# A recurrent network with two mixtures of experts: single interleaved VectorE elements, and down products eight groups behind

### What is the reference?

```python
# one recurrent layer, four times, each on a normalised h with a residual sum
z, xBC, dt = split(h @ Wi)
xs, Bm, Cm = split(silu(cb + sum(xp[:, k:k+L, :] * cw[:, k] for k in range(4))))
dt = softplus(dt + dtb)
hs = hs * exp(dt * A) + (dt * xs) * Bm          # scan over time, 8 heads of 32
y  = einsum(hs, Cm) + D * xs
h  = h + rmsnorm(y * silu(z), gw) @ Wo
# mixture: shared expert plus the best 2 of 16 routed experts, by softmax of x @ router
out = shared(x) + sum_e coeff[:, e] * ((silu(x @ gate[e]) * (x @ up[e])) @ down[e])
# x = x + gate_vector * block(layernorm(x) * (1 + scale) + shift), four times
```

### Which lines change?

In the layers the lists of TensorE, ScalarE and VectorE get a new order. Each tap, each softplus instruction and each part of the decay split is an element of its own, with its own semaphore in place of the chain, and others stand between them. In the mixtures the down product of group k stands behind the gate and up products of group k + 8, with ten buffers in place of three; the coefficient product stands seven groups behind the first product. Only the first unit is normalised ahead of the start; routing goes in batches of one, one and two units in place of two and two, from inside the loop; and a load of coefficients is waited for by pairs of groups in place of halves. The warm-up is three products of 512 columns in place of ten of 128. A helper `warm` is defined in the layers and not called.

```diff
 # TensorE, layers
             xproj(n + 1, 0)
             cTr(n + 1)
-            S(n)
+            xproj(n + 1, 1)
             decay(8 * n + 1)
             decay(8 * n + 2)
-            xproj(n + 1, 1)
+            S(n)
             decay(8 * n + 3)
+            Einter(n)
             hT(n + 2)
             y(8 * n + 0)
-            Einter(n)
+            decay(8 * n + 4)
             dt(n + 2)
...
 # ScalarE, layers
+            Btok_copy(n)
             Gs_copy(n)
             tap(n + 1, 0)
+            E(8 * n + 0)
+            tap(n + 1, 1)
             E(8 * n + 1)
+            E(8 * n + 2)
             Scopy(n)
-            tap(n + 1, 1)
-            E(8 * n + 2)
+            Eint(n)
+            hnT_copy(n + 2)
...
 # VectorE, layers
-            normal(n + 2)
-            gate(n - 1)
-            cT_copy(n + 1)
-            taps(n + 1, 0)
+            taps(n + 1, 0, 2)
+            taps(n + 1, 1, 1)
+            taps(n + 1, 0, 3)
             M(8 * n + 0)
-            taps(n + 1, 1)
+            taps(n + 1, 1, 2)
+            taps(n + 1, 1, 3)
             M(8 * n + 1)
             dt_bias_add(n + 2)
+            M(8 * n + 2)
             start_next(n + 3)
-            M(8 * n + 2)
-            taps(n + 1, 2)
             yinter(n)
+            taps(n + 1, 2, 1)
+            softplus(n + 2, 0)
+            taps(n + 1, 2, 2)
             finish_b(n - 2)
+            taps(n + 1, 2, 3)
+            softplus(n + 2, 1)
+            softplus(n + 2, 2)
             M(8 * n + 3)
+            softplus(n + 2, 3)
             meansq(n - 1)
+            softplus(n + 2, 4)
+            softplus(n + 2, 5)
+            softplus(n + 2, 6)
             M(8 * n + 4)
+            softplus(n + 2, 7)
+            softplus(n + 2, 8)
             M(8 * n + 5)
-            softplus(n + 2)
+            softplus(n + 2, 9)
             residual(n - 1)
+            softplus(n + 2, 10)
             dtx_(n + 1, 0)
             M(8 * n + 6)
+            dtx_(n + 1, 1)
+            split_b(n + 2, 0)
             M(8 * n + 7)
-            dtx_(n + 1, 1)
             finish_a(n - 1)
-            split_b(n + 2)
+            split_b(n + 2, 1)
+            normal(n + 3)
+            split_b(n + 2, 2)
+            gate(n)
+            cT_copy(n + 2)
+            taps(n + 2, 0, 1)
 # mixtures
-    BUFS, WARM = 3, 10
-    HALF = CHUNKS // 2
-    BATCHES = (slice(0, HALF), slice(HALF, CHUNKS))
+    N = UNITS * G
+    LAG, WARM = 8, 3
+    BUFS = LAG + 2
+    BATCHES = ((0,), (1,), (2, 3))
+    TURN_AT, LOGITS_AT = {1: 2, 2: 4, 3: 6}, (1, 6, 11)
...
 # mixtures, TensorE
         turned(0)
-        turned(1)
-        logits(0)
-        logits(1)
-        gate_up(0)
-        gate_up(1)
-        for k in range(UNITS * G):
...
+        for k in range(N + LAG):
+            if k < N:
+                gate_up(k)
+            if k >= LAG:
+                down(k - LAG)
+            for u in range(1, UNITS):
+                if k == TURN_AT[u]:
+                    turned(u)
+            for b, units in enumerate(BATCHES):
+                at = k - LOGITS_AT[b]
+                if at == 0:
+                    logits(b)
+                if 0 <= at - 4 < len(units):
+                    coefficients(units[at - 4])
...
 # mixtures, VectorE
-        route(0)
-        places(0)
-        weights(0)
-        for k in range(UNITS * G):
-            mix(k)
...
+        for k in range(N + LAG):
+            if k < N:
+                product(k)
+            if k >= LAG - 1 and k - LAG + 1 < N:
+                mix(k - LAG + 1)
+            done = k - LAG
+            if done >= G and done % G == 0:
+                add(done // G - 1)
+            for b, units in enumerate(BATCHES):
+                at = k - LOGITS_AT[b]
+                if at == 0:
+                    route(b)
+                elif at == 1:
+                    places(b)
+                elif at == 2:
+                    weights(b)
```

More of the change, by code:

```diff
@@ L108, in __init__ @@
         self.s_w2, self.s_out = sem("s_w2"), sem("s_out")
+        self.s_var, self.s_mod, self.s_rows, self.s_add = (sem(f"moe_{n}") for n in "var mod rows add".split())
 def mamba(nc, ctx, bank, shared, x, W_in, conv_w, conv_b, dt_bias, A_log, D, gate_norm_w, W_out, block_norm_w,
@@ L200, in mamba @@
     s_M, s_y, s_h, s_Gm = sem("s_M"), sem("s_y"), sem("s_h"), sem("s_Gm")
-    s_yt, s_yo, s_g, s_gsq, s_ssq, s_ms2, s_rs2, s_fin, s_finr = (
-        sem(f"s_{n}") for n in "yt yo g gsq ssq ms2 rs2 fin finr".split())
+    s_yt, s_yo, s_g, s_gsq, s_ms2, s_rs2, s_fin, s_finr = (
+        sem(f"s_{n}") for n in "yt yo g gsq ms2 rs2 fin finr".split())
     dchS, dchG = sem("dchS"), sem("dchG")
+    s_sp, s_cp1, s_tap = sem("s_sp"), sem("s_cp1"), [sem(f"s_tap{g}") for g in range(3)]
     def layer(m):
@@ L767, in sumsq, with warm @@
             ins.then_inc(pm_w, 1)
+        def warm(n):
+            if not there(n):
+                return
+            pe.matmul(PM[:, 2 * P:3 * P], ident[:], ident[:], start=True, stop=True)
         def sumturn(n):
@@ L780, in _ @@
             cTr(n + 1)
-            S(n)
+            xproj(n + 1, 1)
             decay(8 * n + 1)
             decay(8 * n + 2)
-            xproj(n + 1, 1)
+            S(n)
             decay(8 * n + 3)
+            Einter(n)
             hT(n + 2)
             y(8 * n + 0)
-            Einter(n)
+            decay(8 * n + 4)
             dt(n + 2)
+            decay(8 * n + 5)
             xproj(n + 1, 2)
-            decay(8 * n + 4)
             inter(n)
+            decay(8 * n + 6)
             y(8 * n + 1)
-            decay(8 * n + 5)
+            sumsq(n - 1)
             y(8 * n + 2)
-            sumsq(n - 1)
-            decay(8 * n + 6)
+            zproj(n + 1, 0)
             sumturn(n - 1)
-            zproj(n + 1, 0)
             outp(n - 1)
+            decay(8 * n + 7)
             zproj(n + 1, 1)
             y(8 * n + 3)
+            y(8 * n + 4)
             xturn(n + 1, 0)
-            decay(8 * n + 7)
-            y(8 * n + 4)
             xturn(n + 1, 1)
+            decay(8 * n + 8)
+            y(8 * n + 5)
             cum(n + 2)
             xproj(n + 2, 3)
-            y(8 * n + 5)
             y(8 * n + 6)
+            bturn(n + 1)
             y(8 * n + 7)
-            bturn(n + 1)
-            decay(8 * n + 8)
             G(n + 1)
@@ L1012, in _ @@
         for n in range(FIRST, STEPS + 1):
+            Btok_copy(n)
             Gs_copy(n)
             tap(n + 1, 0)
+            E(8 * n + 0)
+            tap(n + 1, 1)
             E(8 * n + 1)
+            E(8 * n + 2)
             Scopy(n)
-            tap(n + 1, 1)
-            E(8 * n + 2)
+            Eint(n)
+            hnT_copy(n + 2)
             E(8 * n + 3)
-            hnT_copy(n + 2)
-            Eint(n)
+            E(8 * n + 4)
+            square(n - 1)
             tap(n + 1, 2)
-            square(n - 1)
-            E(8 * n + 4)
+            expv(n + 2)
             E(8 * n + 5)
-            expv(n + 2)
             sums_copy(n - 1)
             E(8 * n + 6)
-            zsilu(n + 1, 0)
             silu(n + 1, 3)
@@ L1033, in _ @@
             silu(n + 1, 2)
+            zsilu(n + 1, 0)
             zsilu(n + 1, 1)
@@ L1038, in _ @@
             tap(n + 2, 3)
-            Btok_copy(n + 1)
-            E(8 * n + 8)
             if n == -2:
@@ L1131, in dt_bias_add, with softplus @@
             V.scalar_tensor_tensor(va[1][:], va[0][:], -1.0, va[0][:], ALU.mult, ALU.max).then_inc(s_v, 1)
-        def softplus(m):
+        def softplus(m, k):
             if not there(m):
                 return
[L1137 to L1152, removed]
@@ L1154, in split_b @@
-        def split_b(m):
+            e, r, s, s2, p = va[2][:], va[3][:], va[4][:], va[5][:], va[6][:]
+            if k == 0:
+                v.wait_ge(s_e, m + 1)
+                need(v, s_cp, m)
+                V.tensor_scalar(r, e, 0.5, 1.0, ALU.mult, ALU.add).then_inc(s_sp, 1)
+                return
+            v.wait_ge(s_sp, 10 * m + k)
+            if k == 1:
+                V.reciprocal(r, r).then_inc(s_sp, 1)
+            elif k == 2:
+                V.tensor_tensor(s, e, r, ALU.mult).then_inc(s_sp, 1)
+            elif k == 3:
+                V.tensor_tensor(s2, s, s, ALU.mult).then_inc(s_sp, 1)
+            elif k == 4:
+                V.tensor_scalar(p, s2, LOG1P[3], None, ALU.mult).then_inc(s_sp, 1)
+            elif k < 8:
+                V.scalar_tensor_tensor(p, p, LOG1P[7 - k], s2, ALU.add, ALU.mult).then_inc(s_sp, 1)
+            elif k == 8:
+                V.scalar_tensor_tensor(p, p, 1.0, s, ALU.add, ALU.mult).then_inc(s_sp, 1)
+            elif k == 9:
+                need(v, pm_w, TURN_M["cum", m - 1] + 1 if m else 0)
+                V.scalar_tensor_tensor(dts[m % 2][:].rearrange("p c h -> p (c h)"), va[0][:], 0.0, p,
+                                       ALU.max, ALU.add).then_inc(s_sp, 1)
+            else:
+                V.scalar_tensor_tensor(by_head(av[:]), dts[m % 2][:], -1.0,
```

(151 more changed lines are left out.)

### What did one profiled run look like?

How to read it: one execution, slowest core, us unless ns; L and a number is a source line. 1 busy time by engine, 2 the same in 40 slices (tenths; PEclk the granted TensorE clock), 3 DMA queues, 4 the chain that set the end, 5 groups by cost and what they waited for, 6 DMA issues and landing times. The chain is left out here.

```text
span 876.7 us, 15814 instructions
## 1 busy us (share of the span) xinstructions
PE 719.4 (82%) x5477; PEld 451.7 (52%) x5477; DVE 607.1 (69%) x1504; ACT 482.8 (55%) x953; POOL 317.5 (36%) x407
## 2 busy tenths in 40 slices
PE   3277699898988988999745599997889898878887
PEld 3245355555555555555425356654455555545555
DVE  1666888899998989889984355665566666634455
ACT  2166788888888888887631222221455665543321
POOL 2527565555665555555553600024303020004000
PEclk8589999999999999999985799998799999997899
DMA  5301020000010000000000233300000000000222
GB/s 134 147 2 27 7 47 17 6 2 3 17 30 8 2 3 3 2 1 2 3 1 0 90 107 100 96 1 1 0 3 1 1 2 1 1 2 21 79 64 85
DMA packets 33337, 24.56 MB, mean 28 GB/s; under 512 B 17469, under 2 KB 25178, under 8 KB 33258
## 3 DMA queue, kind: packets, MB, share of 16 engines
q1 hardware_dynamic: 30746, 22.75, 9.1%
q10 hardware_dynamic: 2512, 0.79, 0.4%
HBM read 19.73 MB, written 1.31 MB: 24 GB/s over the span
## 5 line engine op out<-in xcount | busy, mean ns | idle before, releaser
L601 PE MATMUL bank<-hnT,wi_all 128*128 128x512 f32 x192 | 119.5, 709 | 20.4 <-DVE cv L1186 9.0
L2128 DVE TENSOR_REDUCE mx<-bank 128x2 f32<-128x512 f32 x128 | 83.8, 687 | 56.7 <-PE bank L1988 56.7
L1186 DVE SCALAR_TENSOR_TENSOR cv<-bank,par,cv 128x510 f32<-128x510 f32 x144 | 107.1, 744 | 15.5 <-ACT cv L908 11.9
L1216 DVE SCALAR_TENSOR_TENSOR eb<-eb,Gs 128x512 f32<-128x512 f32 x128 | 99.1, 796 | 7.3 <-POOL Gs L420 4.5
L2081 ACT ACTIVATE Pt<-bank 128x512 f32<-128x512 f32 x128 | 69.5, 595 | 52.6 <-PE bank L2002 52.5
L1988 PE MATMUL bank<-km,q 32*128 32x256 f32 x512 | 77.6, 420 | 21.0 <-ACT Pt L2081 14.0
L1596 ACT ACTIVATE f_sg<-bank 128x512 f32<-128x512 f32 x56 | 33.5, 598 | 103.1 <-PE bank L1524 99.8
L993 ACT ACTIVATE eb<-bank 128x512 f32<-128x512 f32 x128 | 74.6, 598 | 18.3 <-PE bank L722 17.0
L1533 PEld LDWEIGHTS bank<-moe_down,f_it 128*128 128x128 f32 x448 | 58.9, 198 | 40.5 <-DVE f_it L1688 24.6
L1682 DVE TENSOR_TENSOR f_it<-f_sg,bank 128x512 f32<-128x512 f32 x56 | 38.4, 685 | 59.3 <-PE bank L1524 47.8
L453 POOL TENSOR_TENSOR cv<-cv,prod 128x255 f32<-128x255 f32 (+2 forms) x96 | 73.9, 789 | 8.1 <-ACT cv L908 5.5
(11 more groups left out here) (238 smaller groups left out, 1467.0 us busy)
## 6 DMA issues: line engine op xcount, KB each, us to landing
f_cb<-f_rows SPq DMA_DIRECT2D x64, 128.0 KB, 3.0
f_cb<-f_rows SPq DMA_DIRECT2D x64, 64.0 KB, 2.1
cdiag<-negsel SPq DMA_DIRECT2D x8, 256.0 KB, 2.5
cdiag<-cTs SPq DMA_DIRECT2D x128, 3.0 KB
wi_all<-in_W_in SPq DMA_DIRECT2D x1, 1164.0 KB, 9.9
x_tok<-in_x SPq DMA_DIRECT2D x4, 256.0 KB, 14.6
out_x<-x_tok SPq DMA_DIRECT2D x4, 256.0 KB, 2.4
wo_all<-in_W_out SPq DMA_DIRECT2D x1, 512.0 KB, 7.9
```

The costliest lines, as they stand in the source:

```text
L601: pe.matmul(bk[:], wi_all[:, layer(m), off:off + P], hnT[m % 2][:], start=True, stop=True).then_inc(w, 1)
L1186: ins = V.scalar_tensor_tensor(acc[:, :, s:], src[:, :, :SEQ - s], par[:, layer(m), j:j + 1], acc[:, :, s:], ALU.mult, ALU.add)
L1216: V.scalar_tensor_tensor(e[:], e[:], 1.0, Gs[n % 2][:, i // 2, None, :].to_broadcast([P, 4, CHUNK]), ALU.min, ALU.mult).then_inc(s_M, 1)
L2128: V.tensor_reduce(mx[s][:, :, col], PN[H % NB][:].rearrange("p (c t) -> p c t", c=2), AX.X, ALU.max).then_inc(n_r[H % NB], 1)
```

### How long did it take before?

| | before |
|---|---|
| median of 3 runs | 876.62 us |
| profiled execution | 878.47 us, span 876.7 us |
| TensorE (PE) busy | 719.4 us, 82% |
| VectorE (DVE) busy | 607.1 us, 69% |
| ScalarE (ACT) busy | 482.8 us, 55% |
| GpSimd (POOL) busy | 317.5 us, 36% |
| mean granted TensorE clock | 0.905 of full |

### What happened to the run time?

Change in run time: -3.2%.

The changed kernel takes 848.66 us (median of 4 runs, 844.23 to 852.15) against 876.18 us of the kernel before on the same chip: a ratio of 0.968, interval 0.963 to 0.973.

The account below looks back on a forecast made before the run. The prediction took VectorE and TensorE as nearly full in the layers, with TensorE's idle time bounding the gain, and TensorE waiting for coefficients in the mixtures. 19 + 13 + 9 = 41 us from 877 gave 836 us, range 814 to 862.

Parts of the forecast that it names:

- The step that failed: Recurrent layers: pulling dependent VectorE neighbours apart saves 1.8 us per step on VectorE, 1.2 us of it followed by TensorE.
- 18 dependent neighbours: VectorE, each layer step: ten in softplus, six among the taps, two in the decay split; about 0.1 us each.
- the bound of what an order can give: Recurrent layers: TensorE's idle time, 2.5 us of a 24.4 us step, limits what a new order can give.
- the forecast 19: Recurrent layers: 19 us less over 16 steps, at 1.2 us per step.
- the forecast 1.2: Recurrent layers: 1.2 us less per step, as TensorE can't follow all of VectorE's 1.8 us.
- the steady gain times 16: Recurrent layers: 1.2 us per step taken for all 16 steps, 19 us.
- The way to a slower kernel: Layers: single elements wait for ScalarE, 3 us more in each of 16 steps, making 903 us; chance of slower 0.06.
- The first mixture: First mixture: covering TensorE's wait for the coefficients gives 6 us, with the earlier start 9 us.
- The second mixture: Second mixture: start some 4 us earlier, and eight groups cover most of the wait for coefficients; 13 us less.

### Why was the prediction right in its time and wrong in its main step?

**The main cause.** 17.1 of the 26.3 us came off the 15 steps of the recurrent layers, and about half of what a step gained there, 0.95 of 1.89 us, is TensorE's granted clock. Before, TensorE had three gaps of 0.39 to 0.49 us within 3.7 us of each step, its clock fell to 0.50 (1.2 GHz) for the third x projection (2.08 us in place of 1.02), ScalarE's tap came late, and VectorE waited 0.87 us for it. Filler products in those gaps of the old kernel, with nothing else changed, brought the clock from 0.93 to 1.00 and the step from 23.91 to 22.96 us. The new lists of TensorE and ScalarE do so without fillers: with VectorE's old list beside them the step is 22.75 us, and with VectorE's new list 22.02. Of 1.89 us per step some 0.95 so is the clock, 0.21 what the order of the two lists gives beyond it (less or more by what the fillers themselves cost), and 0.73 VectorE's list on top of these. The Trainium skill (Perfetto Trace Analysis, Matmul Optimizations) says that the matmul engine's power follows its use, so that products should run back to back; the trace agrees as far as the granted clock shows it, 0.93 against 1.00.

**The step that failed: the layers' gain was put on VectorE.** The prediction took 18 dependent neighbours at 0.1 us, 1.8 us of VectorE's time per step, of which TensorE could follow by 1.2, 19 us in all. With only VectorE's list put back as it was, the kernel took 852.42 us, against 848.66 with all three lists: VectorE's new order is worth some 4 us of the kernel's time and 0.73 us of a steady step. VectorE's busy time fell by 0.81 us per step, not 1.8. Two steps of the working were wrong. First, the new list pulls only 13 of the 18 neighbours apart: one pair of taps and four pairs of softplus instructions still stand directly one behind the other. At 0.12 us each (the 0.23 us between starts of dependent neighbours less the 0.11 of independent ones) 13 would give an estimated 1.6 us; why only half of that came, no run shows. Second, TensorE's idle time was taken as the bound of what an order can give, and its busy time as fixed. But its idle time fell by only 0.35 us per step (2.29 to 1.94), and its busy time by 1.54 (21.62 to 20.08), since at the full clock the same products take less time (the third x projection 1.02 us in place of 2.08). The sign stood in the stretch that the prediction used: a clock of 0.93.

**That 17.1 us lie near the forecast 19 is luck**, as are the 1.14 us per step, on the average of the 15 intervals, beside the forecast 1.2: another mechanism gave most of them. The time lies in the range of 814 to 862 us, but the gain forecast was 41 us and the measured one 27.5.

**The edges of the pipeline.** The prediction took the steady gain times 16. In the middle 1.89 us per step were saved, 28 us over 15 intervals, but only 17.1 came out: the first two steps after the first residual sum took 26.6 and 22.9 us (before 23.9 each), and the last steps, which are short anyway, gained less or nothing. Part of this is the one execution that was traced, the slowest of the four: with the same code in the layers and only the routing of the second mixture changed, the first two steps took 24.0 and 22.0 us, and the 15 steps 324.7 us in place of 328.3. In the slower execution the first of these steps ran at a clock of 0.87, in the other at 1.00. Another 4.4 us went before the first residual sum. That part isn't settled: with VectorE's old list the first sum stood at 121.4 us, with the new one at 124.3 to 126.1, but in the old kernel with fillers at 123.9.

**The way to a slower kernel** (the single elements wait for ScalarE in every step) was named rightly in kind, not in its wait. With VectorE's new list and the old lists of the other two engines the kernel took 889.8 us, 1.7% more than before, the step 25.6 us. But there VectorE's taps waited at most 0.5 us for ScalarE; TensorE waited 2.1 us for the taps, its clock fell, and the wait of up to 2.6 us came back to VectorE behind TensorE's late products. VectorE's new list pays only beside the other two.

**The first mixture** was sized rightly: 9 us predicted, 9.7 measured (3.8 by the earlier start, 5.9 by the covered wait and what else changed inside it; no run takes these apart).

**The second mixture** was forecast at 13 us and gave 4.3: 3.4 by the earlier start, as said, but 0.9 in place of 9 behind it. Those 0.9 us aren't clear of what one execution differs from another: from its first gate product to the end the old mixture took 78.7 us, and 74.2 in the kernel with fillers in the layers; the new one took 77.7, 76.9 and 75.9 in three traces. The early products did cover the wait for the first coefficients, but the end moved behind the coefficients of the last unit. Their loads are 16 per unit, and the queue issues them one at a time (SP's queue, after; start, length):

```profile
823.27 7.26 SPq L1497 DMA_DIRECT2D f_cb<-f_rows  x16
830.58 0.42 SPq L1504 DMA_DIRECT2D out_x<-x_tok  x1
831.05 0.50 SPq L1491 DMA_DIRECT2D f_rows<-f_cT  x1
833.21 7.46 SPq L1497 DMA_DIRECT2D f_cb<-f_rows  x16
```

7.3 us for 16 issues is 0.45 us each. The last unit's rows left for DRAM only at 831.05 us, after the loads of the unit ahead, and by then all gate and up products were done. TensorE stood idle for 3.38 us, and the last 32 matmuls took 6.94 us, 0.22 us each, where the 32 ahead of them had taken 0.12 each (TensorE, after):

```profile
831.98 3.98 PE L1574 MATMUL bank<-moe_down,f_it 128*128 128x128 f32 x32 [0.49 <-DVE f_it L1727]
839.35 6.94 PE L1574 MATMUL bank<-moe_down,f_it 128*128 128x128 f32 x32 [3.38 <-DVE f_it L1727]
```

The granted clock over those last matmuls was 0.56. Routing the last two units three groups earlier, ahead of the second unit's coefficients, shortened the stretch from 77.7 to 68.9 us and the kernel to 839.85 us: most of the 9 us that the prediction had counted on were there, behind an order that it hadn't followed to the last unit. The Trainium skill (Perfetto Trace Analysis, What "DMA-bound" means) names the issuing sequencer as one thing that binds a kernel on its transfers, seen as a solid track of issues; the trace agrees for two stretches of 8.3 and 7.5 us, with 1.7 us between them in which the rows' store had yet to land.

### What carries over to other kernels?

Read the granted clock beside TensorE's busy time before a step is called bound by another engine, and before its busy time is taken as fixed: here three gaps of under 0.5 us, close together, cost the projection behind them double its time, and products put into them, even useless ones, gave back more than they cost. How close or how long gaps must be for this, no run here varied. Orders of several engines are one change; tested alone, the new list of one engine can lose what the whole gains. When work is put further ahead, follow the last unit's inputs to the end, queue issues included, since that is where the saved wait comes back.

### What did the runs show of the hardware that was not expected?

Work added to TensorE, which with VectorE was the busiest engine, made the kernel faster: six 128-column products per step that nothing reads took TensorE's clock from 0.93 to 1.00 and the kernel from 875.2 to 866.0 us. And a VectorE instruction of 32 columns that waits for the one before it, itself 32 columns wide, starts 0.23 us after it, an independent one (of 512 columns) 0.11 us after it.
